# The first 23 tiles of score maxima of an attention and expert block: reduced by two engines instead of one, with the fills, value products and row stores around them moved

## The chip, the cores and the metric

The kernel runs on one core of a Trainium2 chip. The metric is the device time of one execution in microseconds, the median of several runs. One engine each is meant by TensorE (PE in the profile: matrix products and transposes), VectorE (DVE), ScalarE (ACT), GpSimd (POOL) and SyncE (SP, which here only issues DMAs). SBUF is the memory on the chip that all work from; PSUM is the one that TensorE writes.

## What is computed

```python
mod = (_silu(L0_c) @ L0_wmod).reshape(L0_c.shape[0], 6, 1, -1)
sa, ca, ga, sb, cb, gb = (mod[:, 0], mod[:, 1], mod[:, 2], mod[:, 3], mod[:, 4], mod[:, 5])
...
h = _layernorm(x, axis=-1) * (1 + ca) + sa
x = x + ga * _L0_attn_ref(h, ...)       # 16 heads of 8 columns, 1024 keys, rope on q and k
h = _layernorm(x, axis=-1) * (1 + cb) + sb
x = x + gb * _L0_ffn_ref(h, ...)        # 16 experts, the 4 best of a router
...
# inside the attention
q = apply_rope((x @ Wq.T + bq).reshape(B, T, H, D))
k = apply_rope((x @ Wk.T + bk).reshape(B, T, H, D))
scores = jnp.einsum('bthd,bshd->bhts', q, k) / np.sqrt(D).astype(x.dtype)
attn = jax.nn.softmax(scores, axis=-1)
out = jnp.einsum('bhts,bshd->bthd', attn, v).reshape(B, T, C)
```

x is 2 x 1024 x 128, float32. Softmax needs the greatest score of each query over the 1024 keys of its head; that is the part that the change touches.

## The kernel before

**Layout.** The 2048 tokens are 4 blocks of TB = 512 queries (two to a batch), the 16 heads are 4 groups of HG = 4. A block with a head group is one step m, and there are 16 (NSTEP). q and k are cut into three bf16 parts each (high, middle, low) and go through DRAM (q_rows, k_rows), from where a step loads Qs and Ks: rows 0 to 47 of the partitions hold 8 columns x 6 terms for the first 512 keys, rows 64 to 111 the same for the other 512 keys, and two rows behind each (48, 49 and 112, 113) hold the shift (in Qs) and ones (in Ks). Three sets of Qs, Ks and Vs (NBUF) are used in turn.

**A step.** For each of 16 tiles r (a head and 128 queries) TensorE computes the scores of 128 queries against 1024 keys, two products of 48 rows into the two halves of bank_m (max_tile, line 1412), and VectorE takes the maximum of all 1024 (maxima, line 1110; tensor_reduce, negated). There are two such places in PSUM (bank_m[0] and bank_m[1]), and tile r waits until the maximum of tile r - 2 is done. GpSimd cuts the 16 maxima into two bf16 parts (split_shift, line 746), VectorE turns them (turn_shift, line 1116), SP sends them through DRAM into Qs (bring_shift, line 442), and then TensorE computes the transposed scores with the shift in them (score), ScalarE the exponentials (act_step, line 894), and TensorE their products with Vs.

**What runs ahead.** TensorE and VectorE work on maxima 23 tiles ahead of the exponentials: all 16 of step 0 and SKEW = 7 of step 1 are done before pe_step(0) begins (lines 1581 to 1601). These 23 are called the fill here. Tiles are counted from 0 through all steps, so tile 23 is the first in pe_step(0). In a step n, TILES_AT says at which of its 32 units each further tile stands; tile (2, 0), the first that needs the Qs and Ks of step 2, is at unit 19. VectorE's order in step n is maxima of n + 1, one of n + 2, turn_shift(n + 1), six more of n + 2 (dve_step, line 1139).

**Before the fill.** GpSimd fills constants and two Vs with zeros, then computes rstd of the first layer norm; VectorE normalises x, TensorE transposes it, ScalarE applies the modulation (hT), TensorE projects (project), VectorE ropes (rope, line 1076), ScalarE makes the high and middle parts (first_parts, middle_parts), GpSimd the rests and the low parts (take_rest, low_parts, lines 690 to 715). Part k is of block k // 2, keys for even k and queries for odd. SP stores the rows as they come and loads those of step 0 (lines 546 to 581), and TensorE waits for rope_half, staged[0] and first_heads. While the fill runs, TensorE also makes the values (project_v) and does products that nobody reads (keep_busy); ScalarE evicts the values and then issues nine DMAs that store the rows of batch 1 (store_rows, line 888).

**Order around the change.** Each engine runs its instructions in the written order and waits on semaphores. GpSimd's loop over m is stage_v, cut_weights(m) (splits expert weights of raw_w, which SP loads with load_raw), divide_early, split_shift(m + 1), in this order (lines 773 to 794). SP's order after the maxima of step 0 is bring_shift(0), stage(2), load_raw(0), a wait for all row stores, bring_shift(1) (lines 594 to 599).

## Time and profile before

| | us |
|---|---|
| median of 3 runs | 566.79 |
| lowest and highest | 566.56, 567.84 |
| the profiled execution | 566.08 |
| its span in the profile | 564.3 |

| engine | busy us | share of the span | instructions |
|---|---|---|---|
| TensorE | 538.7 | 95% | 4155 |
| VectorE | 525.8 | 93% | 757 |
| ScalarE | 467.8 | 83% | 827 |
| GpSimd | 163.5 | 29% | 210 |

The attention takes the first 340 us or so, the experts the rest. Busy shares are means over stages with different limits. "Busy" of TensorE is modelled, since matmuls overlap. In the timelines, a row with x14 stands for 14 instructions in a row, its second number is the time that they take together, and brackets at its end give the idle time of that engine just before it and what ended it.

### The profile page before, as it was taken

The numbers are of one execution on the slowest core, as the hardware profiler recorded it, in microseconds if no ns is written. First come the engines' busy times: TensorE is split into PE (matmuls) and PEld (weight loads), VectorE is DVE, ScalarE is ACT, GpSimd is POOL, SyncE is SP. The second block draws the span as 40 slices with busy tenths as digits, with TensorE's granted clock in tenths as the row PEclk, the third lists the DMA queues.
The fourth block names the chain that finished last, engine by engine and source line by source line (L and its number), as shares of the span: only waits on it lengthen the run. The fifth ranks groups of instructions, "written<-read, shape, count | busy, mean of one in ns | idle before, by whom it ended". The sixth has DMA issues, their size and how long they took to land.

```text
span 564.3 us, 11567 instructions
## 1 busy us (share of the span) xinstructions
PE 538.7 (95%) x4155; PEld 267.6 (47%) x4155; DVE 525.8 (93%) x757; ACT 467.8 (83%) x827; POOL 163.5 (29%) x210
## 2 busy tenths in 40 slices
PE   4869999999999999999999999899999999999997
PEld 3436522222222222222222224467887788778885
DVE  8989999999999999999999996589899999989996
ACT  2641499999999999999999996777887899979996
POOL 2676105422446244224422445000070010000000
PEclk9979999999999999999999999999999999999999
DMA  6279431453244324532442253033631359522332
GB/s 213 50 188 313 99 91 29 113 114 89 44 98 115 92 42 97 114 93 43 96 116 89 49 164 118 2 118 113 197 96 56 120 150 307 151 77 93 100 88 76
DMA packets 53426, 62.28 MB, mean 110 GB/s; under 512 B 7388, under 2 KB 35340, under 8 KB 53368
## 3 DMA queue, kind: packets, MB, share of 16 engines
q1 hardware_dynamic: 50920, 58.39, 38.8%
q10 hardware_dynamic: 2448, 3.15, 1.5%
q8 instruction: 33, 0.54, 0.4%
q14 instruction: 25, 0.20, 0.1%
HBM read 45.20 MB, written 16.25 MB: 109 GB/s over the span
## 4 chain that ended last, share of the span: by engine, by line
PE 76%; DVE 12%; ACT 6%; issue 2%; POOL 1%; DMA 1%; SPq 0%; DVEq 0%; ACTq 0%; POOLq 0%
PE bank_o L1446 25%; PE bank_e L1428 14%; PE bank_m L1418 10%; DVE g_sb L1310 5%; PE bank_m L1622 3%; PE bank_m L1624 3%; PE bank_m L1623 3%; ACT g_hi L991 3%; DVE g_lo L1318 3%; PE bank_e L1635 3%; PE bank_e L1632 3%; PE bank_e L1633 2%; PE bank_e L1513 2%; PE bank_o L1455 2%; ACT oT L914 1%
## 5 line engine op out<-in xcount | busy, mean ns | idle before, releaser
L1113 DVE TENSOR_REDUCE neg_max<-bank_m 128x1 f32<-128x1024 f32 x256 | 295.3, 1218 | 6.3 <-PE bank_m L1418 3.1
L907 ACT ACTIVATE prob<-bank_e 128x512 f32<-128x512 f32 x480 | 259.6, 598 | 34.0 <-PE bank_e L1428 28.3
L1446 PE MATMUL bank_o<-prob,Vs 128*32 128x256 f32 (+1 forms) x1968 | 158.1, 399 | 0.9
L1418 PE MATMUL bank_m<-Ks,Qs 48*128 48x512 bf16 x512 | 127.2, 385 | 5.6 <-DMA Ks<-k_rows 3.9
L1428 PE MATMUL bank_e<-Qs,Ks 50*128 50x512 bf16 x480 | 125.7, 384 | 0.3 <-ACT prob L907 0.3
L991 ACT CAST g_hi<-g_sb 128x512 fp32r<-128x512 f32 x128 | 78.5, 625 | 19.7 <-DVE g_sb L1310 15.4
L1318 DVE TENSOR_TENSOR g_lo<-g_sb,g_hi 128x512 fp32r<-128x512 f32 x128 | 83.2, 691 | 6.3 <-ACT g_hi L991 1.3
L977 ACT ACTIVATE g_sb<-bank_m,bias 128x512 f32<-128x512 f32 x128 | 84.3, 687 | 3.8 <-PE bank_m L1624 3.8
L1446 PEld LDWEIGHTS bank_o<-prob,Vs 128*32 128x32 f32 x1968 | 40.8, 108 | 96.8 <-ACT prob L907 81.9
L1310 DVE TENSOR_TENSOR g_sb<-g_sb,cb 128x512 f32<-128x512 f32 x124 | 80.6, 691 | 5.3 <-ACT g_sb L977 4.1
L1428 PEld LDWEIGHTS bank_e<-Qs,Ks 50*128 50x128 bf16 x480 | 26.9, 93 | 99.3 <-ACT prob L907 97.1
L1622 PE MATMUL bank_m<-h_hi,w_hi 128*128 128x512 f32 x128 | 51.0, 398 | 0.0
L1624 PE MATMUL bank_m<-h_hi,w_lo 128*128 128x512 f32 x128 | 49.9, 390 | 0.0
L1623 PE MATMUL bank_m<-h_lo,w_hi 128*128 128x512 f32 x128 | 49.9, 390 | 0.0
L741 POOL TENSOR_TENSOR Vs<-v_all,bv_sb 128x256 f32<-128x256 f32 x16 | 11.6, 725 | 130.1 <-PE bank_o L1446 130.0
L759 POOL TENSOR_TENSOR rden_p<-sums_sb,neg_one 128x16 f32<-128x16 f32 x14 | 40.8, 2914 | 2.4 <-ACT sums_sb L920 2.4
L1632 PE MATMUL bank_e<-g_hi,w_hi 128*128 128x512 f32 x96 | 38.1, 397 | 1.0 <-ACT g_hi L991 1.0
L1635 PE MATMUL bank_e<-g_lo,w_hi 128*128 128x512 f32 x96 | 38.0, 395 | 0.0
L1633 PE MATMUL bank_e<-g_hi,w_lo 128*128 128x512 f32 x96 | 37.4, 390 | 0.0
L1418 PEld LDWEIGHTS bank_m<-Ks,Qs 48*128 48x128 bf16 x512 | 26.3, 95 | 9.4 <-issue 7.0
L1622 PEld LDWEIGHTS bank_m<-h_hi,w_hi 128*128 128x128 f32 x128 | 24.0, 188 | 7.0 <-issue 2.0
L1624 PEld LDWEIGHTS bank_m<-h_hi,w_lo 128*128 128x128 f32 x128 | 24.0, 188 | 5.1
(183 smaller groups left out, 516.4 us busy)
## 6 DMA issues: line engine op xcount, KB each, us to landing
cb<-comb_rows SPq DMA_DIRECT2D x62, 256.0 KB, 3.3
Qs<-q_rows SPq DMA_DIRECT2D x32, 192.0 KB, 3.9
Ks<-k_rows SPq DMA_DIRECT2D x31, 192.0 KB, 4.5
raw_w<-in_w SPq DMA_DIRECT2D x32, 128.0 KB, 2.7
high_rows<-high_w SPq DMA_DIRECT2D x16, 256.0 KB, 2.0
low_rows<-low_w SPq DMA_DIRECT2D x16, 256.0 KB, 2.7
w_hi<-high_rows SPq DMA_DIRECT2D x16, 256.0 KB, 4.2
w_lo<-low_rows SPq DMA_DIRECT2D x16, 256.0 KB, 4.8
```

What stands on the lines that cost most here:

```text
L907: act.activation(prob[:, at:at + wide, :], bank_e[:, bank * TB:(bank + wide) * TB].rearrange("p (a t) -> p a t", t=TB), ACT.Exp, scale=flo ...
L977: act.activation(g_sb[:, q, c, :], bank_m[q][:, c * TB:(c + 1) * TB], ACT.Gelu, bias=bias[p][:, c:c + 1]).then_inc(gelu_ok, 1)
L991: act.copy(g_hi[:, q, c, :], g_sb[:, q, c, :]).then_inc(ghi_ok, 1)
L1113: dve.tensor_reduce(neg_max[q][:, r:r + 1], bank_m[r % 2][:, :], AX.X, ALU.max, negate=True).then_inc(max_ok, 1)
L1310: dve.tensor_tensor(g_sb[:, q, c, :], g_sb[:, q, c, :], weights, ALU.mult).then_inc(gc_ok, 1)
L1318: dve.tensor_tensor(g_lo[:, q, c, :], g_sb[:, q, c, :], g_hi[:, q, c, :].bitcast(F32), ALU.subtract).then_inc(glo_ok, 1)
L1418: mm = pe.matmul(bank_m[r % 2][:, half * TB:(half + 1) * TB], Qs[q][rows, hh, t * P:(t + 1) * P], Ks[q][rows, hh, :], start=True, stop=True)
L1428: pe.matmul(bank_e[:, bank * TB:(bank + 1) * TB], Ks[p][rows, hh, at * P:(at + 1) * P], Qs[p][rows, hh, :], start=True, stop=True).then_in ...
L1446: mm = pe.matmul(bank_o[hh * VW:(hh + 1) * VW, cols], Vs[p][:, half * (KT // 2) + at, hh, :], prob[:, (phase * UNITS + u) % RING, cols], s ...
L1622: pe.matmul(bank, w_hi[p][:, 0, chunk], h2_hi[:, cols], start=True, stop=False)
L1623: pe.matmul(bank, w_hi[p][:, 0, chunk], h2_lo[:, cols], start=False, stop=False)
L1624: pe.matmul(bank, w_lo[p][:, 0, chunk], h2_hi[:, cols], start=False, stop=True).then_inc(h_mm, 1)
```

## The change

Seven things are changed together; the steps of the attention from tile 23 on and the experts are as they were.

- **Maxima of the fill.** For the first 23 tiles (NFILL) TensorE makes two other products: the scores A of the first 512 keys from 48 rows, and B - A, the other 512 keys' scores less the first's, in one product of 112 rows, against diff_k. Rows 0 to 47 of diff_k are the negated keys of the first half (negate_keys, by VectorE), rows 64 to 111 the keys of the other half, rows 32 to 63 zeros except where keys stand. ScalarE computes relu(B - A) from PSUM into over (take_over), and VectorE computes -(A + relu(B - A)) and its minimum over 512 columns, which is the negated maximum. In the compiled program that is two instructions, the second reads the accumulator.
- **Fills.** GpSimd fills rows 32 to 63 of Qs0, diff_k0, Qs1 and diff_k1 (HG heads, HG / 2 for the last) and Vs0 (from VectorE) ahead of rstd. The fills of ones in Vs move from behind the last low part to the middle of the parts.
- **Values.** TensorE does project_v(0) and (1) and ten unread products ahead of the first tile, then project_v(2) and (3) behind tiles 1 and 3, and one unread product instead of three behind the other tiles. ScalarE's order of parts, evictions and take_over is written out by hand.
- **Stores.** ScalarE's nine row stores go to SP, three (keys) ahead of bring_shift(0) and six (queries) behind it; the six loads of constants go behind stage(2). ScalarE waits for the stores at unit 18 of step 0.
- **Gates.** GpSimd's ten small gate rows go from ahead of split_shift(0) to m = 2.
- **Loads.** SP loads the other half of step 0's keys into diff_k0 first and into Ks0 later, and a part of step 1's into diff_k1.
- **Parts.** q_part and k_part become one tensor for each batch.

```diff
+            sp.wait_ge(diff_zero, 2 * B)
             sp.wait_ge(ones_set, 1)
...
             for hh in range(HG):
-                sp.dma_start(Ks[0][HALF:HALF + ROWS, hh, :],
+                sp.dma_start(diff_k[0][HALF:HALF + ROWS, hh, :],
...
             stage(sp, 1, 1)
+            sp.dma_start(diff_k[1][HALF:HALF + ROWS, :, :],
...
+            sp.dma_start(Ks[0][HALF:HALF + ROWS, :, :],
...
+            sp.wait_ge(part_lo, 2 * NBLK)
+            for part in range(3):
+                store_keys(sp, 1, slice(0, H * D), part, slice(0, T), rows_late)
+            bring_shift(sp, 0, 0)
+            for part in range(3):
+                for n in range(2, NBLK):
+                    store_queries(sp, n, slice(0, H * D), part, rows_late)
+            stage(sp, 2, 2)
             sp.dma_start(wo_sb[:, :], woT).then_inc(in_consts, 16)
...
             sp.dma_start(b2_sb[:, :], b2).then_inc(in_late, 16)
-            bring_shift(sp, 0, 0)
-            stage(sp, 2, 2)
             load_raw(sp, 0)
...
+            pool.wait_ge(const_ok, 4)
+            for m in range(B):
+                pool.memset(Qs[m][HALF // 2:HALF, :, :], 0.0).then_inc(diff_zero, 1)
+                pool.memset(diff_k[m][HALF // 2:HALF, :, :], 0.0).then_inc(diff_zero, 1)
+            pool.wait_ge(diff_zero, 2 * B)
+            pool.memset(Vs[0][:, :, :, :], 0.0).then_inc(zeroed, 1)
             pool.memset(Vs[1][:, :, :, :], 0.0).then_inc(zeroed, 1)
...
             for k in range(2, 2 * NBLK):
+                if k == NBLK + 1:
+                    pool.wait_ge(zeroed, N_ZEROED)
+                    for p in range(NBUF):
+                        pool.memset(Vs[p][:, :, :, D:D + 1], 1.0).then_inc(vones_ok, 1)
                 take_rest(k)
...
-            gates()
             split_shift(0)
             for m in range(NSTEP):
+                if m == 2:
+                    gates()
...
+            def take_over(g):
+                act.wait_ge(max_mm, g + 1)
+                wait(act, max_ok, g - NOVER + 1)
+                act.activation(over[g % NOVER][:, :], bank_m[g % 2][:, TB:2 * TB], ACT.Relu).then_inc(max_over, 1)
...
-            store_rows(act, 1, slice(0, H * D), rows_late)
...
+                    if n == 0 and u == RING - 6:
+                        act.wait_ge(rows_late, 16 * N_STORES)
...
+                if g < NFILL:
+                    dve.wait_ge(max_over, g + 1)
+                    dve.tensor_tensor_reduce(out=over[g % NOVER][:, :], in0=bank_m[r % 2][:, 0:TB], in1=over[g % NOVER][:, :], scale=-1.0,
+                                             scalar=3.0e38, op0=ALU.add, op1=ALU.min,
+                                             accum_out=neg_max[q][:, r:r + 1]).then_inc(max_ok, 1)
...
+            def negate_keys(m, hh):
+                dve.tensor_scalar(diff_k[m][0:ROWS, hh, :], Ks[m][0:ROWS, hh, :], -1.0, None, ALU.mult).then_inc(diff_ok, 1)
...
+                    pe.matmul(bank_m[r % 2][:, 0:TB], Qs[q][0:ROWS, hh, t * P:(t + 1) * P], Ks[q][0:ROWS, hh, :],
+                              start=True, stop=True)
+                    pe.wait_ge(diff_ok, m * HG + hh + 1)
+                    pe.matmul(bank_m[r % 2][:, TB:2 * TB], Qs[q][0:HALF + ROWS, hh, t * P:(t + 1) * P],
+                              diff_k[m][0:HALF + ROWS, hh, :], start=True, stop=True).then_inc(max_mm, 1)
...
+            project_v(0)
+            project_v(1)
+            keep_busy(10, bank_s[0])
...
-                if r in (2, 4, 6, 8):
-                    project_v(r // 2 - 1)
-                elif r > 8:
-                    keep_busy(3, bank_s[0])
+                if r in (1, 3):
+                    project_v(2 + r // 2)
+                elif r > 3:
+                    keep_busy(1, bank_s[0])
```

GpSimd's first instructions before, from its constants to the first rest (rstd twice):

```order
L678 MEMSET neg_one 128x16
L679 MEMSET e_base 128x64
L681 MEMSET Vs 128x1024
L682 MEMSET Vs 128x1024
L688 ISA
L688 TENSOR_TENSOR rstd<-veps,neg_half 128x8 x2
L696 TENSOR_TENSOR rest<-roped,k_part 128x512
```

and now:

```order
L703 MEMSET neg_one 128x16
L704 MEMSET e_base 128x64
L709 MEMSET Qs 32x2048
L710 MEMSET diff_k 32x2048
L709 MEMSET Qs 32x2048
L710 MEMSET diff_k 32x1024
L712 MEMSET Vs 128x1024
L713 MEMSET Vs 128x1024
L714 MEMSET Vs 128x1024
L720 ISA
L720 TENSOR_TENSOR rstd<-veps,neg_half 128x8 x2
L728 TENSOR_TENSOR rest<-roped,k_part 128x512
```

Five fills stand in front of rstd that did not, four of them of bf16.

SP's queue before, around the first bring_shift (L446 and L450); L404 stores queries, L417 and L425 are stage, L456 and L458 raw_w:

```order
L404 DMA q_rows<-q_part 128x512
L588 DMA wo_sb<-in_woT 128x128
L589 DMA bo_sb<-in_bo 128x128
L590 DMA rw_sb<-in_router_w 128x16
L591 DMA rb_sb<-in_router_b 128x16
L592 DMA b_sb<-in_b1T 128x32
L593 DMA b_sb<-in_b 16x128
L446 DMA shift_rows<-shift_T 4x32x32
L450 DMA Qs<-shift_rows 2x2048 x2
L417 DMA Qs<-q_rows 48x4x512
L425 DMA Ks<-k_rows 48x4x512
L417 DMA Qs<-q_rows 48x4x512
```

and now from the shift on (behind the last row shown come five more constants and raw_w):

```order
L457 DMA shift_rows<-shift_T 4x32x32
L461 DMA Qs<-shift_rows 2x2048 x2
L422 DMA q_rows<-q_part 384x1x512 x2
L422 DMA q_rows<-q_part 128x2x512 x2
L422 DMA q_rows<-q_part 128x512 x2
L428 DMA Qs<-q_rows 48x4x512
L436 DMA Ks<-k_rows 48x4x512
L428 DMA Qs<-q_rows 48x4x512
L436 DMA Ks<-k_rows 48x4x512
L615 DMA wo_sb<-in_woT 128x128
```

Twelve DMAs, six stores and six constants, now stand between the shift of step 0 and raw_w that did not.

ScalarE's order now, from the high part of block 2's queries to the exponentials (L874 first_parts, L880 middle_parts, L893 values, L900 take_over, L960 exponentials):

```order
L874 CAST q_part<-roped 128x512
L893 COPY v_all<-bank_o 128x512
L880 CAST q_part<-rest 128x512
L874 CAST k_part<-roped 128x512
L893 COPY v_all<-bank_e 128x512
L900 ACTIVATE over<-bank_m 128x512
L880 CAST k_part<-rest 128x512
L874 CAST q_part<-roped 128x512
L900 ACTIVATE over<-bank_m 128x512 x2
```

Before, no instruction of ScalarE stood between TensorE's tile and VectorE's maximum; now there is one for each tile, and the last parts and evictions stand among them.

## Rows read from the trace of the kernel before

**Rows 1.** Busy time by stretch, core 0: us, then each engine's busy us, PEclk, DMA.

```profile
34.60:39.00 4.40, 3.38 (x14) 2.07 (x14) 3.49 (x3) 0.85 (x2) 2.85 (x3) 0.50 0.88 259
82.00:102.00 20.00, 19.77 (x216) 5.26 (x208) 19.77 (x19) 19.05 (x38) 7.06 (x9) 1.00 0.40 92
```

**Rows 2.** Timeline of VectorE: start us, us, then line, operation, tiles and idle time before.

```profile
64.28 2.42 DVE L1113 TENSOR_REDUCE neg_max<-bank_m 128x1 f32<-128x1024 f32 x2 [1.13 <-PE bank_m L1418]
...
75.96 0.20 DVE L1119 STREAM_TRANSPOSE shift_T<-shift_parts 128x32 bf16<-128x32 bf16 x1
76.19 18.57 DVE L1113 TENSOR_REDUCE neg_max<-bank_m 128x1 f32<-128x1024 f32 x16
...
94.98 18.57 DVE L1113 TENSOR_REDUCE neg_max<-bank_m 128x1 f32<-128x1024 f32 x16
```

**Rows 3.** The same view of GpSimd, first 15 us.

```profile
1.04 0.95 POOL L681 MEMSET Vs<- 128x1024 f32 x1
1.93 0.95 POOL L682 MEMSET Vs<- 128x1024 f32 x1
7.45 1.64 POOL L688 TENSOR_TENSOR rstd<-veps,neg_half 128x8 f32<-128x8 f32 x1 [4.57 <-DVE veps L1044]
```

**Rows 4.** The same view of VectorE, first 12 us.

```profile
1.82 1.76 DVE L1032 MEMSET ones_row<- 2x2048 bf16 x1 [0.36 <-issue]
3.75 0.91 DVE L1033 MEMSET Vs<- 128x1024 f32 x1 [0.16 <-issue]
4.77 1.65 DVE L1038 BATCH_NORM_STATS2 stats<-x_sb 128x6 f32<-128x128 f32 x8
...
9.12 2.14 DVE L1049 TENSOR_SCALAR xn<-x_sb,mv,rstd 128x128 f32<-128x128 f32 x8 [0.84 <-POOL rstd L688]
```

**Rows 5.** The timeline of all engines, from the last projections to the first maxima.

```profile
30.16 0.61 PE L1410 MATMUL bank_e<-wmod_sb,silu_w 128*128 128x128 f32 x4
...
31.55 0.61 ACT L839 CAST q_part<-roped 128x512 bf16<-128x512 f32 x1
...
32.52 1.15 POOL L696 TENSOR_TENSOR rest<-roped,q_part 128x512 f32<-128x512 f32 x1
...
34.64 1.04 PE L1418 MATMUL bank_m<-Ks,Qs 48*128 48x512 bf16 x4 [3.87 <-DMA Ks<-k_rows]
...
39.86 16.17 DVE L1113 TENSOR_REDUCE neg_max<-bank_m 128x1 f32<-128x1024 f32 x14 [1.08 <-PE bank_m L1418]
```

**Rows 6.** The line of the rope's sum: count, duration ns min/median/max, first and last start.

```profile
L1094 DVE TENSOR_TENSOR roped<-rope_a,rope_b x8: 692/1080/1691, 16.0 to 32.9; 128x512 f32<-128x512 f32 x8
```

**Rows 7.** Timeline of TensorE at the end of the first maxima.

```profile
61.49 0.39 PE L1418 MATMUL bank_m<-Ks,Qs 48*128 48x512 bf16 x2
...
62.67 0.39 PE L1428 MATMUL bank_e<-Qs,Ks 50*128 50x512 bf16 x1
...
63.64 0.60 PE L1418 MATMUL bank_m<-Ks,Qs 48*128 48x512 bf16 x2
```

**Rows 8.** Timeline of GpSimd, step 0 and the start of step 1.

```profile
66.87 0.61 POOL L509 TENSOR_TENSOR high_w<-raw_w,ones_w 128x256 fp32r<-128x256 f32 x1 [10.76 <-DMA raw_w<-in_w]
...
74.99 0.22 POOL L750 TENSOR_TENSOR shift_parts<-neg_max,ones_w 128x16 bf16<-128x16 f32 x1 [5.32 <-DVE neg_max L1113]
...
85.94 0.73 POOL L741 TENSOR_TENSOR Vs<-v_all,bv_sb 128x256 f32<-128x256 f32 x1 [10.43 <-PE bank_o L1446]
```

**Rows 9.** Timeline of SP's queue: DMA issues.

```profile
42.87 2.20 SPq L404 DMA_DIRECT2D q_rows<-q_part  x3
...
48.78 1.25 SPq L593 DMA_DIRECT2D b_sb<-in_b  x1
...
62.60 0.44 SPq L458 DMA_DIRECT2D raw_w<-in_w  x1
```

**Rows 10.** ScalarE's issues of L404, ns min/median/max; landing of raw_w (L458), us.

```profile
L404 ACTq DMA_DIRECT2D q_rows<-q_part x6: 587/910/1365, 46.7 to 54.1; - x6
...
DMA to landing us min/median/max: 2.3/2.6/4.7
```

More of the change, by code:

```diff
@@ L201, in block_program @@
         with ExitStack() as cutting:
-            q_part = cutting.enter_context(nc.sbuf_tensor("q_part", [P, 3, NBLK, TB], BF16))
-            k_part = cutting.enter_context(nc.sbuf_tensor("k_part", [P, 3, NBLK, TB], BF16))
+            cutting.enter_context(nc.sbuf_tensor("first_places", [P, FIRST_PLACES, TB], F32))
+            over = [cutting.enter_context(nc.sbuf_tensor(f"over{i}", [P, TB], F32)) for i in range(NOVER)]
+            diff_k = [cutting.enter_context(nc.sbuf_tensor(f"diff_k{i}", [P, h, TB], BF16)) for i, h in enumerate((HG, HG // 2))]
+            q_part, k_part = [], []
+            for b in range(B):
+                q_part.append(cutting.enter_context(nc.sbuf_tensor(f"q_part{b}", [P, 3, 2, TB], BF16)))
+                k_part.append(cutting.enter_context(nc.sbuf_tensor(f"k_part{b}", [P, 3, 2, TB], BF16)))
         prob = sba("prob", [P, RING, TB])
@@ L404, in store_queries @@
             eng.dma_start(q_rows[n, heads, Q_ROWS[part], :],
-                          q_part[heads, part, n, :].unsqueeze(1).broadcast_to([count, terms, TB])).then_inc(done, 16)
-        def store_rows(eng, b, heads, done):
-            for part in range(3):
-                store_keys(eng, b, heads, part, slice(0, T), done)
-                for j in range(2):
-                    store_queries(eng, 2 * b + j, heads, part, done)
+                          q_part[n // 2][heads, part, n % 2, :].unsqueeze(1).broadcast_to([count, terms, TB])).then_inc(done, 16)
         def stage_queries(sp, m, p, half):
@@ L695, in take_rest @@
                 wait(pool, part_lo, k - 3)
-                pool.tensor_tensor(rest[:, n % 2, w, :], roped[:, n % 2, w, :], (q_part, k_part)[w][:, 0, n, :],
+                pool.tensor_tensor(rest[:, n % 2, w, :], roped[:, n % 2, w, :], (q_part, k_part)[w][n // 2][:, 0, n % 2, :],
                                    ALU.subtract).then_inc(part_rest, 1)
@@ L701, in low_parts @@
                 n, w = k // 2, 1 - k % 2
-                part = (q_part, k_part)[w]
+                part = (q_part, k_part)[w][n // 2]
                 pool.wait_ge(part_rest, k + 1)
                 pool.wait_ge(part_mid, k + 1)
-                pool.tensor_tensor(part[:, 2, n, :], rest[:, n % 2, w, :], part[:, 1, n, :],
+                pool.tensor_tensor(part[:, 2, n % 2, :], rest[:, n % 2, w, :], part[:, 1, n % 2, :],
                                    ALU.subtract).then_inc(part_lo, 1)
@@ L715, in _ @@
             low_parts(2 * NBLK - 1)
-            pool.wait_ge(zeroed, N_ZEROED)
-            for p in range(NBUF):
-                pool.memset(Vs[p][:, :, :, D:D + 1], 1.0).then_inc(vones_ok, 1)
-            pool.wait_ge(vones_ok, NBUF)
             def gates():
@@ L875, in _ @@
             middle_parts(3)
-            for k in range(2 * B, 2 * NBLK):
-                first_parts(k)
-                middle_parts(k)
-                if k == 2 * NBLK - 2:
-                    values(0)
-            for n in range(1, NBLK):
-                values(n)
-            act.wait_ge(part_hi, 4 * B)
-            act.wait_ge(part_mid, 4 * B)
-            act.wait_ge(part_lo, 4 * B)
-            store_rows(act, 1, slice(0, H * D), rows_late)
+            first_parts(4)
+            middle_parts(4)
+            first_parts(5)
+            values(0)
+            middle_parts(5)
+            first_parts(6)
+            values(1)
+            take_over(0)
+            middle_parts(6)
+            first_parts(7)
+            take_over(1)
+            take_over(2)
+            values(2)
+            middle_parts(7)
+            take_over(3)
+            take_over(4)
+            values(3)
+            for g in range(5, NFILL):
+                take_over(g)
             for k in range(3):
@@ L1225, in weigh @@
                                   ALU.mult).then_inc(comb_ok, 1)
+            dve.wait_ge(staged[0], 48)
+            negate_keys(0, 0)
             for r in range(MAXU):
                 maxima(0, 0, r)
+                if r + 1 < HG:
+                    negate_keys(0, r + 1)
+                if r == MAXU - 4:
+                    dve.wait_ge(staged[1], 64)
+                    for hh in range(HG // 2):
+                        negate_keys(1, hh)
             maxima(1, 1, 0)
```

43 lines of the change are left out of this document (30 added, 13 removed).

## Prediction

> **What bounds the kernel now.** I read the busy time by stretch first: from 82 to 102 us, a steady stretch of the attention, VectorE is busy 19.77 us, ScalarE 19.05 [rows 1]. TensorE shows 19.77 too, but its ends are modelled, so this view does not choose. The timeline of VectorE does: 16 maxima take 18.57 us in one piece, the next piece begins 18.79 us later (76.19, 94.98), and between them stands only the transpose, with no wait noted [rows 2]. One maximum costs 1.155 us, a step 16 x 1.155 + 0.31 = 18.79 us. VectorE has nothing spare from tile 23, the first of step 0, at 64.28 [rows 2], to the end of the attention. What the change gains or loses before 64.28 therefore arrives at the end whole, and so does any stall of VectorE behind it. The feed-forward stage is untouched. The case is decided in the first 80 us.
>
> **Edit 1, the fills on GpSimd.** Ahead of its first rstd GpSimd now has 2048, 2048, 2048 and 1024 bf16 elements per partition to fill (Qs0, diff_k0, Qs1, diff_k1) and Vs0, 1024 f32, which VectorE had. Today two fills of 1024 f32 start at 1.04 and 1.93, then GpSimd is idle until rstd at 7.45 [rows 3], and VectorE normalises behind that at 9.12 [rows 4]. What does a bf16 fill cost? On VectorE 2048 bf16 take 1.76 us and 1024 f32 take 0.91: 0.83 ns for each element more, and nothing for its bytes [rows 4]. GpSimd's pace is 0.89 us for 1024 [rows 3], so 7168 / 1024 x 0.87 = 6.1 us (between the two), three Vs fills 2.7, two added waits 0.1 each: 1.04 + 6.1 + 2.7 + 0.2 = 10.0. **Rstd starts 2.5 us late.** Were zeros filled by four bytes, 6.1 would be 3.0, the last fill would end at 6.9, ahead of 7.45, and the delay would be 0; the other end is 3.0 us, with 0.35 for a wait. I take 2.5, as the bf16 row is the nearest.
>
> Beside this stands a rule of the Trainium skill (VectorE: DVE Perf Modes, Zero memsets can be issued as uint32): a fill takes a cycle per element whatever its type, and a zero fill issued as 32-bit words halves the elements. The two VectorE rows agree with its first half; by its second half this term would be 0 and the forecast 2.5 us lower.
>
> Nothing absorbs the delay. The code makes the normalised x, the transposes, hT, the projections and the ropes each wait for the one before, and VectorE ends its wait for rstd and starts at once [rows 4]. The fill that VectorE loses was hidden: it ended at 4.66, and the statistics start at 4.77, when x has landed [rows 4]. SP's new wait for the fills ends near 7.3, about where its stores of ones begin today. Up to the last rope all moves by 2.5. Below I use the old clock and add the 2.5 at the end.
>
> **Edit 2, how the maxima start.** Today the first tile starts at 34.64, when its keys have landed. Now TensorE first does two value products (about 1.16 each) and ten filler products (about 0.29 each): 30.77 + 2.3 + 2.9 = 36.0 [rows 5]. ScalarE's queue is behind too: first_parts(5) at 31.55, values(0), middle_parts(5) after a rest of GpSimd that ended at 33.67 and now ends 0.27 later for the fills of ones in front of it, first_parts(6), values(1), and at 36.75 take_over(0). Up to take_over(5) stand ten entries of some 0.6 us, 5.9 us, and 0.7 of waits for GpSimd's rest(7) and for a value product. The negations of keys run on VectorE beside GpSimd's last parts, and such a neighbour has a price: roped takes 0.69 us at best, 1.08 in the median and 1.69 at worst [rows 6]. I give the three negations 0.4 together (0 to 2). Take_over(5) starts at 43.7, its maximum ends at 45.1; today VectorE, at tile 3 from 39.86, is done with tile 5 at 43.3 [rows 5].
>
> **Edit 3, the pace of the 23 tiles.** VectorE's own share falls from 1.155 us to about 0.69 (roped, also 128x512) and a second, small instruction that reads the accumulator, 0.08 to 0.2 (the transpose of 0.20 is the nearest small row [rows 2]). But a PSUM bank now goes through three engines before it can be refilled. Tile start to the reader 0.64 today (63.64 to 64.28 [rows 2, 7]), for ScalarE, which reads only the second product, I take 0.73; Relu 0.60, as the copies and casts of 512 [rows 5]; hand-over 0.05; VectorE 0.77; hand-over 0.10: 2.25 us for a bank, two banks, **1.12 us a tile**. Bounds 1.01 (0.64 and a Relu of 0.55) and 1.23 (sum 0.75, read-out 0.2, hand-overs 0.17). Against 1.155 tiles 6 to 22 gain 0.6 us. Tile 22 starts at 44.1 + 16 x 1.12 = 62.0, today at 61.49. One filler product instead of three behind it brings the first score 0.6 us later and not 1.18, at 62.6 against 62.67 [rows 7], and tile 23 reaches VectorE at 64.3, against 64.28. **The fill gains 0**, from -1.9 (pace 1.01) to +2. The value and filler products taken out were in VectorE's shade: nothing.
>
> **Edit 4, the queue of SP.** VectorE's turn_shift(1) waits for GpSimd's split_shift(1), and that stands behind cut_weights(0), which waits for raw_w. Today raw_w's second half is issued at 62.60, GpSimd starts on it at 66.87, and has 5.32 us to spare in front of the maxima at 74.99 [rows 8, 9]; VectorE turns at 75.96 [rows 2]. Now SP issues, between bring_shift(0) and raw_w, six query stores that were ScalarE's and the six constants that stood earlier. Turn_shift(0) comes at 57.45 (tile 16: 44.1 + 11.2 + 2.15), both copies of the shift are issued at 60.25 (2.6 later, 0.2 for the start). Six stores 4.4 (three took 2.20 [rows 9]; 3.5 to 5.5 by 0.587 or 0.910 each [rows 10]), stage(2) 2.6 (1.8 at 0.44 an issue, as the last in the rows, 3.3 with two as long as 1.25), six constants 4.0 (2.8 at 0.47 each to 4.9, as today, from the end of the stores at 45.07 to 50.03), and half a microsecond: raw_w's second half at 71.8 [rows 9]. It arrives after 3.5 (2.6, the median, to 4.3, today's) [rows 8 to 10], GpSimd needs 2.8 for its four rows of some 0.7 and 0.55 for the split: 78.6. VectorE wants it at 75.96. **A stall of 2.7 us, from 0 to 6**, and VectorE has no slack for it.
>
> The other moves have cover. ScalarE waits for the stores at unit 18, about 72.8, and they have landed by about 70. TensorE wants stage(2) at unit 19, about 73, landed by 71.5; beyond 0.8 us of lateness VectorE would stand still as well. The shift of step 0 lands at about 61.8, wanted at 62.6. The gates, ten short GpSimd rows, go where it waits 10.43 us for TensorE [rows 8]. ScalarE had nothing else to do when it issued the stores.
>
> **Sum.** 2.5 + 0 + 2.7 = +5.2 us. The profiled execution took 566.08 us (span 564.3): 571.3. The median of the runs, 566.79, is 0.7 above it, so I forecast 572.0 for the median.
>
> **Rivals.** (a) Zero fills by four bytes: edit 1 costs 0, the stall stays, 569.5. For it: half the bytes. Against: VectorE's bf16 fill. (b) raw_w in time, with everything in edit 4 at its low end, 75.2: no stall, 569.3. For it: the key stores are done by then, so the DMA engines are less loaded than today. (c) Neither: 566.8. (d) **Faster**: in the loop of the fill the hand-overs overlap better than I count, and VectorE's own 0.77 us sets the pace. Its place is tiles 6 to 22, its price 17 x 0.35 = 6.0 us. With both delays it gives 566.0; with raw_w in time, 572.0 - 6.0 - 2.7 = 563.3, and from a pace of 0.90 down that is faster. Against: a bank cannot be refilled before its maximum is done, and there are two. (e) TensorE's clock. The granted clock was 0.50 of 2.4 GHz in 34.6 to 39 [rows 1], behind an idle time of 3.87 us [rows 5]. With one filler per tile TensorE works about 0.75 of every 1.12 us; if it fell to 1.2 GHz a tile would start 0.43 later, 0.21 per tile, 3.7 us: 575.7. Against: no gap longer than 0.4 us.
>
> **Chances.** Forecast 0.50, (a) 0.13, (b) 0.17, (c) 0.07, (d) 0.05, (e) 0.08. The range leaves out (d), part of (c) and the far end of (e): 567.0 to 577.0, with both delays at their bounds in it. A measurement of this kernel can tell 0.2%, 1.1 us, from no change. Slower by more 0.80 (forecast, (e), nearly all of (a) and (b)), same 0.12, faster 0.08.
>
> **What would show it.** Edit 1: rstd at 10.0, the normalised x at 11.6. Edit 2: VectorE's first maximum at about 40 on the new clock. Edit 3: maxima 1.1 us apart, with idle time in front that ScalarE ends, and the first score at 65.1. Edit 4: idle time of VectorE in front of the second transpose, ended by GpSimd, whose high_w waits for raw_w. I am wrong if a fill of Qs takes under 1 us, if that transpose has no idle time in front, or if the maxima are under 0.9 apart.

## The result, and the profile after

| | before | after |
|---|---|---|
| median of 10 runs, us | 566.62 | 570.35 |
| profiled execution, us | 566.08 | 570.68 |
| its span, us | 564.3 | 568.9 |

The ratio of the times is 1.0058, with a 95% interval of 1.0038 to 1.0077; the medians differ by 3.7 us, against 5.2 forecast. Two of the ten runs after, of 579 and 583 us, were in a slower state; the ratio is of means without such runs, the medians in this document keep them, and without these two the median after is 569.96, 3.3 us above before. A second set of runs of the same kernel, with the experiments below, gave 570.53 and 1.0050 (1.0031 to 1.0069).

The timeline of GpSimd answers to [rows 3].

```profile
1.16 1.80 POOL L709 MEMSET Qs<- 32x2048 bf16 x1
...
10.15 1.66 POOL L720 TENSOR_TENSOR rstd<-veps,neg_half 128x8 f32<-128x8 f32 x1
```

A bf16 fill costs by its elements on GpSimd too: 2048 take 1.80 us. Rstd starts at 10.15 in place of 7.45, and no idle time stands in front of it any more. TensorE, next in the chain, in the same view:

```profile
13.11 1.09 PE L1449 MATMUL bank_o<-id_f,xn 128*128 128x128 f32 x4 [2.49 <-DVE xn L1101]
...
15.29 9.31 PE L1459 MATMUL bank_m<-hT,wqk_sb 128*128 128x512 f32 x16
...
40.37 0.37 PE L1491 MATMUL bank_m<-Ks,Qs 48*128 48x512 bf16 x1 [1.28 <-DMA diff_k<-k_rows]
```

The first projections (sixteen products) take 9.31 us. In the profile of the kernel before they took less:

```profile
12.58 7.72 PE L1386 MATMUL bank_m<-hT,wqk_sb 128*128 128x512 f32 x16
```

So the last rope's sum starts at 37.18 us in place of 32.9 (32.89 in the timeline, [rows 6]), 4.3 later where 2.5 was forecast. The difference of 9.31 and 7.72 comes back in the experiments. VectorE's timeline, to be laid beside [rows 2] and the last row of [rows 5]; the row at 47.90 is tile 5:

```profile
37.18 1.51 DVE L1146 TENSOR_TENSOR roped<-rope_a,rope_b 128x512 f32<-128x512 f32 x1
...
41.73 0.69 DVE L1168 CUSTOM_DVE_ANT_0 over<-bank_m,over 128x512 f32<-128x512 f32 x1 [1.88 <-ACT over L900]
...
47.90 0.69 DVE L1168 CUSTOM_DVE_ANT_0 over<-bank_m,over 128x512 f32<-128x512 f32 x1 [0.28 <-ACT over L900]
...
64.20 0.69 DVE L1168 CUSTOM_DVE_ANT_0 over<-bank_m,over 128x512 f32<-128x512 f32 x1 [0.50 <-ACT over L900]
64.81 0.08 DVE L1168 DVE_READ_ACCUMULATOR2_ANT neg_max<- 128x1 f32 x1
65.13 0.69 DVE L1168 CUSTOM_DVE_ANT_0 over<-bank_m,over 128x512 f32<-128x512 f32 x1 [0.23 <-ACT over L900]
...
66.33 0.69 DVE L1168 CUSTOM_DVE_ANT_0 over<-bank_m,over 128x512 f32<-128x512 f32 x1 [0.50 <-ACT over L900]
...
67.42 2.41 DVE L1173 TENSOR_REDUCE neg_max<-bank_m 128x1 f32<-128x1024 f32 x2 [0.39 <-PE bank_m L1499]
...
81.10 0.21 DVE L1183 STREAM_TRANSPOSE shift_T<-shift_parts 128x32 bf16<-128x32 bf16 x1 [1.91 <-POOL shift_parts L785]
81.24 18.29 DVE L1173 TENSOR_REDUCE neg_max<-bank_m 128x1 f32<-128x1024 f32 x16
...
99.75 18.57 DVE L1173 TENSOR_REDUCE neg_max<-bank_m 128x1 f32<-128x1024 f32 x16
```

A shared maximum is 0.69 us and 0.08 for the accumulator, and the second starts 0.61 after the first, so both are done after 0.69. Two tiles fill 2.13 us (64.20 to 66.33), with idle times of 0.23 and 0.50 that ScalarE ends: 1.065 a tile. Tile 23, the first maximum that VectorE takes alone, starts 3.14 late against 64.28 [rows 2], so the fill took back about 1.15 of the 4.3. Then comes a new wait of 1.91 us in front of the second transpose, which GpSimd ends. GpSimd and SP show where it is from. GpSimd's timeline, which answers to [rows 8]:

```profile
77.80 0.61 POOL L520 TENSOR_TENSOR high_w<-raw_w,ones_w 128x256 fp32r<-128x256 f32 x1 [17.08 <-DMA raw_w<-in_w]
```

SP's queue, with [rows 9]:

```profile
62.80 0.56 SPq L461 DMA_DIRECT2D Qs<-shift_rows  x2
63.40 4.71 SPq L422 DMA_DIRECT2D q_rows<-q_part  x6
68.14 1.46 SPq L428 DMA_DIRECT2D Qs<-q_rows  x1
...
71.11 0.44 SPq L615 DMA_DIRECT2D wo_sb<-in_woT  x1
...
74.43 0.43 SPq L469 DMA_DIRECT2D raw_w<-in_w  x1
```

Between the shift and raw_w stand 4.7 us of query stores, 3.0 of stage(2) and 2.9 of constants. Raw_w is taken up 3.4 us after its last issue, GpSimd's four rows and the split follow, and VectorE, done with its maxima at 79.19 (81.10 less 1.91), waits. The second transpose is 5.14 late, the maxima of the next step (99.75 against 94.98 [rows 2]) 4.77, and the span 4.6: of the stall some 0.4 comes back around the sixteen maxima in between, 18.29 us in place of 18.57.

The granted clock in the fill, from the busy time by stretch (us, then each engine's busy us, PEclk, DMA), with [rows 1]:

```profile
40.00:50.00 10.00, 8.17 (x41) 4.76 (x41) 5.76 (x17) 6.98 (x13) 6.87 (x7) 1.00 0.81 197
50.00:60.00 10.00, 8.61 (x38) 4.61 (x38) 6.67 (x21) 5.37 (x9) 0.41 (x3) 1.00 0.93 272
```

It holds at 1.00, with TensorE idle for 1.4 to 1.8 of 10 us.

### The profile page after: what moved, and what is told of

Read it like the earlier page. It is cut to its first block, busy times and chain, and to the rows that moved or that the text cites. A ratio compares the mean times of both kernels' runs of the same rounds, so it can differ in the third digit from the quotient of the medians.

```text
span 568.9 us, 11597 instructions
## 1 busy us (share of the span) xinstructions
PE 540.4 (95%) x4129; PEld 266.7 (47%) x4129; DVE 518.9 (91%) x785; ACT 481.0 (85%) x850; POOL 170.6 (30%) x215
## 4 chain that ended last, share of the span: by engine, by line
PE 71%; DVE 11%; ACT 7%; POOL 3%; issue 3%; SPq 2%; DMA 2%; ACTq 0%; POOLq 0%; DVEq 0%
PE bank_o L1527 24%; PE bank_e L1509 13%; PE bank_m L1499 8%; DVE g_sb L1383 5%; PE bank_m L1708 3%; PE bank_m L1710 3%; PE bank_m L1709 3%; ACT g_hi L1044 3%; DVE g_lo L1391 3%; PE bank_e L1721 3%; PE bank_e L1718 3%; PE bank_e L1719 2%; PE bank_o L1536 2%; ACT oT L967 1%; SPq L422 1%
## 5 line engine op out<-in xcount | busy, mean ns | idle before, releaser
L960 ACT ACTIVATE prob<-bank_e 128x512 f32<-128x512 f32 x480 | 259.2, 597 | 19.5 <-PE bank_e L1509 13.4
L1173 DVE TENSOR_REDUCE neg_max<-bank_m 128x1 f32<-128x1024 f32 x233 | 268.4, 1215 | 3.6 <-PE bank_m L1499 0.6
L1499 PE MATMUL bank_m<-Ks,Qs 48*128 48x512 bf16 x466 | 117.2, 380 | 1.1 <-DVE neg_max L1173 1.1
L520 POOL TENSOR_TENSOR high_w<-raw_w,ones_w 128x256 fp32r<-128x256 f32 x32 | 19.7, 615 | 24.3 <-DMA raw_w<-in_w 24.3
```

What stands on the lines that cost most here:

```text
L960: act.activation(prob[:, at:at + wide, :], bank_e[:, bank * TB:(bank + wide) * TB].rearrange("p (a t) -> p a t", t=TB), ACT.Exp, scale=flo ...
L1173: dve.tensor_reduce(neg_max[q][:, r:r + 1], bank_m[r % 2][:, :], AX.X, ALU.max, negate=True).then_inc(max_ok, 1)
L1499: mm = pe.matmul(bank_m[r % 2][:, half * TB:(half + 1) * TB], Qs[q][rows, hh, t * P:(t + 1) * P], Ks[q][rows, hh, :], start=True, stop=True)
```

## The experiments

All times are medians. The kernel before took 566.6 to 567.0 in the comparisons, and each ratio is to it, with its 95% interval.

**1 to 4: the two costs, and TensorE's slow start**

*Fills by four bytes.*

```diff
-                pool.memset(Qs[m][HALF // 2:HALF, :, :], 0.0).then_inc(diff_zero, 1)
-                pool.memset(diff_k[m][HALF // 2:HALF, :, :], 0.0).then_inc(diff_zero, 1)
+                pool.memset(Qs[m][HALF // 2:HALF, :, :].bitcast(F32), 0.0).then_inc(diff_zero, 1)
+                pool.memset(diff_k[m][HALF // 2:HALF, :, :].bitcast(F32), 0.0).then_inc(diff_zero, 1)
```

> GpSimd writes the zeros of Qs and diff_k as 4-byte elements, half as many, all else as in the changed kernel (570.3 us against 566.6 before). Theory: the fills cost their 2.7 us and, behind the 2.5 us for which TensorE then idles ahead of its first transposes, 1.2 us more in project(0) at half pace; with half as many elements rstd starts near 7.3, xn near 9.1, the first roped at 16.0, and the time is 566.5 (565.8 to 567.3). Rival: the fills cost no more than their 2.7 and the slow products something of their own: 567.7. Rival: the start is hidden by the waits of the hand-over to the attention: 570.3, no change.

Measured: 567.34, ratio 0.9997 (0.9983 to 1.0011). GpSimd's timeline:

```profile
1.16 0.94 POOL L709 MEMSET Qs<- 32x1024 f32 x1
...
7.31 1.65 POOL L720 TENSOR_TENSOR rstd<-veps,neg_half 128x8 f32<-128x8 f32 x1 [0.17 <-DVE veps L1096]
```

A fill of Qs takes 0.94 and no longer 1.80, and rstd waits for VectorE again. The time is 3.0 us less than after. The first rival (567.7) is nearer than the theory (566.5): the fills cost their own delay, and little more. The rule of the Trainium skill that the prediction set beside this term (VectorE: DVE Perf Modes, Zero memsets can be issued as uint32) is stated there for VectorE; by these two profiles it holds on GpSimd too.

*raw_w ahead of the query stores.*

```diff
             bring_shift(sp, 0, 0)
+            load_raw(sp, 0)
             for part in range(3):
                 for n in range(2, NBLK):
                     store_queries(sp, n, slice(0, H * D), part, rows_late)
...
             sp.dma_start(b2_sb[:, :], b2).then_inc(in_late, 16)
-            load_raw(sp, 0)
```

> The two loads of raw_w are issued on SP right behind the shift's three, ahead of the six query stores; all else as in the changed kernel. Theory: high_w waited for raw_w alone, so turn_shift(1) starts its 1.9 us earlier and the time is 568.5 (568.0 to 569.2). Rival: the stores and stage(2) come 0.9 us later and step 1's maxima on tile set 2 or ScalarE's wait for the rows take the gain: 570 or more.

Measured: 568.19, ratio 1.0018 (1.0005 to 1.0030), 2.2 us less than after. GpSimd's timeline, and then VectorE's:

```profile
65.55 0.61 POOL L520 TENSOR_TENSOR high_w<-raw_w,ones_w 128x256 fp32r<-128x256 f32 x1 [5.34 <-DMA raw_w<-in_w]
```

```profile
78.61 0.20 DVE L1183 STREAM_TRANSPOSE shift_T<-shift_parts 128x32 bf16<-128x32 bf16 x1
```

GpSimd has raw_w 12 us sooner, and nothing is noted in front of the transpose. No wait for stage(2) or the stores, 0.9 us later, has come up in its place.

*Both.*

> Both edits at once: 4-byte zeros, and raw_w ahead of the query stores. Theory: the two costs lie one behind the other on one chain and add: 570.3 - 3.8 - 1.8 = 564.7 (564.0 to 565.6), faster than before. Rival: with the fill's start 3.8 us earlier the next wait at turn_shift(1) (the stores of image 1, the shift rows) comes up and part of it stays: 566 or more.

Measured: 565.98, ratio 0.9972 (0.9956 to 0.9989). It is faster than before, but not as fast as the theory said (564.7). The time is the rival's, the cause is not: no wait stands in front of the second transpose. What is slow in its one profile (566.04 us) stands at TensorE:

```profile
12.52 9.16 PE L1459 MATMUL bank_m<-hT,wqk_sb 128*128 128x512 f32 x16
```

The first projections are as slow as in the changed kernel (9.16 and 9.31), though TensorE did not idle in front of them here. That spoke against my reason for them.

*Eight products of the identity in the idle time.*

```diff
             pe.wait_ge(in_ident, 16)
+            for i in range(8):
+                pe.matmul(bank_s[1][:, 0:P], id_f[:, :], id_f[:, :], start=True, stop=True)
             transpose_x(0)
```

> TensorE does eight products of the 128 x 128 identity with itself, into a bank that nobody reads, between its products of wmod_sb and the first transposes; all else as in the changed kernel. Theory: project(0) ran at half pace because TensorE had idled 2.5 us ahead of it; with that idle filled it runs at 0.43 us a product, the first roped comes 1.2 us earlier, and the time is 569.1 (568.6 to 569.6). Rival: the slow products have another cause (their operands, the order of the loads): no change, 570.3.

Measured: 568.61, ratio 1.0029 (1.0013 to 1.0044), 1.7 us less than after and at the edge of the theory's range; its reason, the idle time, falls further down. TensorE's timeline:

```profile
10.48 3.72 PE L1472 MATMUL bank_e<-id_f 128*128 128x128 f32 x16
14.03 0.61 PE L1449 MATMUL bank_o<-id_f,xn 128*128 128x128 f32 x4
...
15.66 7.10 PE L1459 MATMUL bank_m<-hT,wqk_sb 128*128 128x512 f32 x16 [0.59 <-ACT hT L867]
```

The transposes begin 0.9 later than without, but take 0.61 us for four where they took 1.09, and the projections take 7.10. The long times are a matter of the clock, as the weight loads say too: in the profiles without these products they are first some 0.86 and then 0.43 us apart, a factor of two (1.2 against 2.4 GHz). In the changed kernel the step falls at about 19.7 us:

```profile
18.84 0.34 PEld L1459 LDWEIGHTS bank_m<-hT,wqk_sb 128*128 128x128 f32 x1 [0.52 <-issue]
19.69 0.22 PEld L1459 LDWEIGHTS bank_m<-hT,wqk_sb 128*128 128x128 f32 x1 [0.52 <-issue]
20.15 0.19 PEld L1459 LDWEIGHTS bank_m<-hT,wqk_sb 128*128 128x128 f32 x1 [0.24 <-issue]
```

The granted clock in the view by stretch reads 1.00 there all the same, so it does not show this.

**5 to 8: the sharing, and what limits it**

*All three edits at once.*

> The three edits at once: 4-byte zeros, raw_w ahead of the query stores, and the eight products of the identity ahead of the first transposes. With the first two alone the time was 566.0 and project(0) still ran its first four or so weight loads 0.86 us apart. Theory: TensorE's low clock at project(0) is what was left there, so this gives 566.0 - 1.7 = 564.3 (563.6 to 565.2) and weight loads 0.43 us apart from 12.6 us on. Rival: with no idle ahead of the transposes the products change nothing: 566.0.

Measured: 567.11, ratio 0.9999 (0.9986 to 1.0012): 1.1 us slower than with two, where the theory said 1.7 faster. The error was mine. With the small fills there is no idle time left to fill; the eight products take 3.6 us at the low clock, and the transposes begin at 14.01 where they began at 10.39. The projections do take 7.10 us, but that gives back less. All four kernels of this part carry these products, so they are compared with each other.

*The maxima by VectorE alone again.*

```diff
-NFILL = MAXU + SKEW
+NFILL = 0
...
-                sp.dma_start(diff_k[0][HALF:HALF + ROWS, hh, :],
+                sp.dma_start(Ks[0][HALF:HALF + ROWS, hh, :],
...
-            dve.wait_ge(staged[0], 48)
-            negate_keys(0, 0)
...
-                    keep_busy(1, bank_s[0])
+                    keep_busy(3, bank_s[0])
```

with the other negations, take_over and the two added loads out as well.

> As the kernel with the three edits (expected 564.3), but the first 23 maxima are again taken by VectorE alone from two products of 48 rows, with no negations, no work of ScalarE, no difference's product and its loads back in Ks[0], and three unread products after each tile; the moved stores and loads stay. Theory: the sharing gives the fill nothing: 23 tiles at 1.17 us against 1.065 are 2.4 us more, the negations (0.9 at the start, 1.4 between) and the later first maximum (0.9 for ScalarE's part) that go are 2.3 to 3.2 less, so 564.0 (563.2 to 564.8). Rival: the negations lie beside waits and only the first counts: 566.0.

Measured: 568.49, ratio 1.0018 (1.0004 to 1.0033), 1.4 us slower than with the sharing: the rival, short of its 1.7. VectorE's timeline of this kernel:

```profile
38.96 19.72 DVE L1161 TENSOR_REDUCE neg_max<-bank_m 128x1 f32<-128x1024 f32 x17 [1.36 <-PE bank_m L1481]
...
66.93 2.42 DVE L1161 TENSOR_REDUCE neg_max<-bank_m 128x1 f32<-128x1024 f32 x2 [1.13 <-PE bank_m L1481]
```

and of the one with three edits:

```profile
39.29 0.69 DVE L1168 CUSTOM_DVE_ANT_0 over<-bank_m,over 128x512 f32<-128x512 f32 x1 [1.11 <-ACT over L900]
...
65.07 2.41 DVE L1173 TENSOR_REDUCE neg_max<-bank_m 128x1 f32<-128x1024 f32 x2 [0.39 <-PE bank_m L1501]
```

The sharing begins only 0.3 us later, although a negation and ScalarE's part precede it, and ends 1.9 sooner; from the last rope to tile 23 it is 29.6 us for 31.2. My 2.3 to 3.2 for those counted work that lies in waits anyway.

*The product of 112 rows first.*

```diff
-                    pe.matmul(bank_m[r % 2][:, 0:TB], Qs[q][0:ROWS, hh, t * P:(t + 1) * P], Ks[q][0:ROWS, hh, :],
-                              start=True, stop=True)
                     pe.wait_ge(diff_ok, m * HG + hh + 1)
                     pe.matmul(bank_m[r % 2][:, TB:2 * TB], Qs[q][0:HALF + ROWS, hh, t * P:(t + 1) * P],
-                              diff_k[m][0:HALF + ROWS, hh, :], start=True, stop=True).then_inc(max_mm, 1)
+                              diff_k[m][0:HALF + ROWS, hh, :], start=True, stop=True).then_inc(max_first, 1)
+                    pe.matmul(bank_m[r % 2][:, 0:TB], Qs[q][0:ROWS, hh, t * P:(t + 1) * P], Ks[q][0:ROWS, hh, :],
+                              start=True, stop=True).then_inc(max_mm, 1)
...
-                act.wait_ge(max_mm, g + 1)
+                act.wait_ge(max_first, g + 1)
...
                     dve.wait_ge(max_over, g + 1)
+                    dve.wait_ge(max_mm, g + 1)
```

> As the kernel with the three edits, but of each of the first 23 tiles the product of 112 rows goes first, with a semaphore of its own on which ScalarE starts, and the product of 48 rows second. Theory: each bank's round of 2.13 us for two tiles is products, ScalarE's 0.60, VectorE's 0.77 and the handing over between them, one behind the other, so ScalarE's earlier start by one product of 0.32 takes 0.16 off a tile: 0.16 x 20 = 3.2, 561.1 (560.3 to 562.5). Rival: the pace is VectorE's own with its waits for one semaphore, and nothing moves: 564.3. Rival: the fill is shorter, but the stores of image 1 or the shift come late in turn: 563.

Measured: 565.24, ratio 0.9965 (0.9951 to 0.9979), 1.9 us less than the kernel with three edits. VectorE's timeline:

```profile
49.49 0.69 DVE L1170 CUSTOM_DVE_ANT_0 over<-bank_m,over 128x512 f32<-128x512 f32 x1 [0.25 <-ACT over L901]
...
50.45 0.69 DVE L1170 CUSTOM_DVE_ANT_0 over<-bank_m,over 128x512 f32<-128x512 f32 x1 [0.26 <-ACT over L901]
```

The pace is 0.96 and even, in place of 0.93 and 1.20 in turn. It was the round of a bank that set 1.065, and not VectorE's own work.

*Separate waits, three buffers.*

```diff
-NOVER = 2
-FIRST_PLACES = 7
+NOVER = 3
+FIRST_PLACES = 6
...
+                    wait(pe, max_over, m * MAXU + r - 1)
                     pe.wait_ge(diff_ok, m * HG + hh + 1)
...
+                    wait(pe, max_ok, m * MAXU + r - 1)
                     pe.matmul(bank_m[r % 2][:, 0:TB], Qs[q][0:ROWS, hh, t * P:(t + 1) * P], Ks[q][0:ROWS, hh, :],
```

> As the last one, and the product of 112 rows of tile g + 2 waits only for ScalarE's part of tile g (max_over), not for the maximum, with three buffers of over in place of two (the third takes the place of one of the seven first places of prob). Theory: the round falls apart in two that overlap, and the pace goes to 0.85 to 0.9 us (VectorE's 0.77 and one handing over): 0.19 x 21 = 4.0, 560.3 (559.0 to 562). Rival: VectorE still waits for the product of 48 rows of the tile two on, which waits for its own maximum, and this gives what the order alone gives: 561.1. Rival: something behind the fill (stores, shift, raw_w) takes the gain: 563 or more.

Measured: 565.11, ratio 0.9957 (0.9940 to 0.9974), the same as the order alone within a few tenths. TensorE's timeline, and then the busy time by stretch:

```profile
49.59 0.38 PE L1496 MATMUL bank_m<-diff_k,Qs 112*128 112x512 bf16 x1
49.91 0.39 PE L1499 MATMUL bank_m<-Ks,Qs 48*128 48x512 bf16 x1
50.22 0.49 PE L1600 MATMUL bank_e<-xn,id_f 128*128 128x128 f32 x2
50.55 0.38 PE L1496 MATMUL bank_m<-diff_k,Qs 112*128 112x512 bf16 x1
```

```profile
50.00:60.00 10.00, 10.00 (x43) 4.33 (x43) 7.80 (x25) 6.42 (x11) 1.13 (x3) 1.00 0.72 247
```

0.32, 0.31 and 0.33 us for the three products of a tile are 0.96, the pace of VectorE, and TensorE has no idle time between them: by these rows it is the bound now, with the unread product a third of it. It was already with the order alone, where it is busy for 10.00 us of the same stretch, so nothing was left for the separate waits. No run shows the pace without this bound, as the one that takes the unread product out changes the clock.

**9 to 12: the best version, the unread product, the fills alone, and the same kernel again**

*The split kernel without the products of the identity.*

> As the kernel with the two products of a tile split and three buffers of over (565.1), but without the eight products of the identity at the start; 4-byte zeros and the early raw_w stay. Theory: with no idle ahead of the transposes those products cost more (the transposes began at 14.1 us in place of 10.4) than the faster project(0) gave back; the kernel with all three edits took 1.1 us more than that with two, so 564.0 (563.2 to 564.9). Rival: the 1.1 were chance: 565.1.

Measured: 564.11, ratio 0.9937 (0.9919 to 0.9955). **This beats both kernels**, by 2.9 us against before. The 1.1 us of the identity's products come again as 1.0.

*And without the unread products.*

```diff
                 if r in (1, 3):
                     project_v(2 + r // 2)
-                elif r > 3:
-                    keep_busy(1, bank_s[0])
...
                 max_tile(1, 1, r)
-                keep_busy(1, bank_s[0])
```

> As the last one, without the unread product after each of tiles 4 to 22. In the profile of the split kernel TensorE is busy 10.0 of 10 us in the fill, with 0.32, 0.32 and 0.31 us a tile for its three products, and the pace is 0.95. Theory: TensorE in order is now the bound, and the unread product is a third of it; without it the pace goes to VectorE's 0.77 and some handing over, 0.80 to 0.85, so 19 x 0.12 = 2.3 less: 561.7 (560.8 to 563). Rival: TensorE falls to the low clock with that idle time, and the products of 0.6 us put the pace back to 1.2 or more: 567 to 570. Rival: the pace is ScalarE's and VectorE's handing over, and nothing moves: 564.0.

Measured: 571.13, ratio 1.0056 (1.0033 to 1.0079), 7.0 us slower: the rival. The busy time by stretch, in a profiled execution that was the slowest of the eleven (573.77):

```profile
34.00:40.00 6.00, 4.59 (x26) 2.70 (x24) 3.71 (x9) 3.93 (x8) 5.40 (x6) 0.89 0.74 215
40.00:50.00 10.00, 10.00 (x24) 3.25 (x23) 5.30 (x17) 5.96 (x11) 3.65 (x4) 0.50 0.88 162
...
70.00:80.00 10.00, 10.00 (x56) 2.45 (x55) 6.12 (x5) 4.97 (x10) 0.00 (x0) 0.52 0.40 53
```

and in that of the version before it, with the unread products:

```profile
34.00:40.00 6.00, 4.52 (x23) 2.82 (x21) 3.53 (x9) 3.74 (x7) 5.33 (x6) 0.82 0.72 213
40.00:50.00 10.00, 10.00 (x44) 4.45 (x43) 6.49 (x19) 7.08 (x13) 3.43 (x4) 0.94 0.89 170
```

The clock is 0.50 of 2.4 GHz through the fill and for most of step 0 behind it. But it fell in both, at 38.7 and 37.9 us, behind 1.4 and 1.5 us in which TensorE waits for keys and ahead of the first product that was taken out (43.1). With the unread products it is 1.00 again from 42 us on; without them it stays at 0.50 until almost 80. Until 43 us both do the same work, so why it rose in one and not in the other by then is not shown. That its staying low is not chance, the other executions say: without these products the mean clock of all eleven is 0.979 or less, with them it is 0.994 or more in nine of ten. In the fill two products a tile, 0.55 and 0.53 apart, give 1.08 us, and tile 23 comes 4.1 us later than in the version before. As much again and more is lost behind the fill: the second transpose is 9.5 late (83.49 for 73.99), since from 70 to 80 VectorE is busy for 6.12 of 10 us, where it has nothing to spare. The price that I gave this rival, 567 to 570, was that of the fill alone and missed this.

*The kernel before with the fills alone.* GpSimd's four bf16 fills go into rows of Qs and Ks that are loaded later, and Vs0 moves from VectorE.

```diff
+            pool.wait_ge(const_ok, 4)
+            for m in range(B):
+                pool.memset(Qs[m][HALF // 2:HALF, :, :], 0.0).then_inc(diff_zero, 1)
+                pool.memset(Ks[m][HALF // 2:HALF, 0:(HG, HG // 2)[m], :], 0.0).then_inc(diff_zero, 1)
+            pool.wait_ge(diff_zero, 2 * B)
+            pool.memset(Vs[0][:, :, :, :], 0.0).then_inc(zeroed, 1)
...
-            dve.memset(Vs[0][:, :, :, :], 0.0).then_inc(zeroed, 1)
```

> The kernel before with one part of the change alone: GpSimd's four bf16 fills of the same shapes (into the 32 rows of Qs and Ks that the loads write later) and the fill of Vs0 moved from VectorE to GpSimd. Theory: rstd starts at 10.15 in place of 7.45, TensorE idles 2.5 us ahead of the transposes, project(0) runs its first four or five weight loads 0.86 us apart, and nothing before turn_shift(1) takes that up: 566.8 + 2.7 + 1.2 = 570.7 (569.5 to 571.3). Rival: the low clock at project(0) is chance and not the idle time's: 566.8 + 2.7 = 569.5 with one or two slow loads. Rival: the start is covered: 566.8.

Measured: 569.40, ratio 1.0042 (1.0024 to 1.0059), 2.4 us more than before: the rival that leaves the clock to chance. TensorE's timeline, behind an idle time of 2.58 us:

```profile
15.44 8.21 PE L1393 MATMUL bank_m<-hT,wqk_sb 128*128 128x512 f32 x16
```

*The changed kernel again.*

> The changed kernel itself again, for a second profile of it and a time beside the others. If the idle time of 2.5 us ahead of the transposes sets the low clock, its first four or five weight loads of project(0) are 0.86 us apart again; if it is chance, one or two. Time 570.3 (569.8 to 571).

Measured: 570.53, as given above. Its profiled execution took 568.97 us (span 567.2), and TensorE's timeline, and then VectorE's, read

```profile
15.30 7.79 PE L1459 MATMUL bank_m<-hT,wqk_sb 128*128 128x512 f32 x16
```

```profile
40.11 0.69 DVE L1168 CUSTOM_DVE_ANT_0 over<-bank_m,over 128x512 f32<-128x512 f32 x1 [1.76 <-ACT over L900]
...
65.80 2.42 DVE L1173 TENSOR_REDUCE neg_max<-bank_m 128x1 f32<-128x1024 f32 x2 [0.39 <-PE bank_m L1499]
...
79.43 0.21 DVE L1183 STREAM_TRANSPOSE shift_T<-shift_parts 128x32 bf16<-128x32 bf16 x1 [1.86 <-POOL shift_parts L785]
```

The same program, idle for the same 2.5 us in front, ran the same sixteen products in 7.79 us here and in 9.31 there. The weight loads show when the clock rose:

```profile
16.28 0.34 PEld L1459 LDWEIGHTS bank_m<-hT,wqk_sb 128*128 128x128 f32 x1 [0.52 <-issue]
16.92 0.19 PEld L1459 LDWEIGHTS bank_m<-hT,wqk_sb 128*128 128x128 f32 x1 [0.30 <-issue]
17.35 0.19 PEld L1459 LDWEIGHTS bank_m<-hT,wqk_sb 128*128 128x128 f32 x1 [0.24 <-issue]
```

That is about 16.7 us here, the gap of 0.64 being part slow and part fast, and 19.7 in the first profile: 3 us later, which at half the clock costs 1.5. The profiles together:

| what TensorE did ahead of the transposes | time of the first sixteen projections, us, one profile each |
|---|---|
| waited 2.5 us for xn | 9.31, 7.79 (the changed kernel twice), 8.80 (raw_w early), 8.21 (fills alone) |
| went straight on | 7.72 (before), 7.91 (fills by four bytes), 9.16 (both edits), 7.70 (best version), 8.18 (no unread products) |
| eight products of the identity | 7.10 or 7.11 in all five |

The first two lines overlap, so the theory that the idle time makes them slow falls. TensorE begins at the low clock, and the moment at which it rises differs from one execution to the next. The Trainium skill (TensorE: Matmul & The Clock Gate, What you observe) says as well that it varies between runs, by 0.5 us to either side; the two profiles of this kernel are 3 us apart, and the measurement decides. Nine profiles are too few to say that the idle time adds nothing.

## Why the prediction came out as it did

Direction and range held: slower by more than 0.2%, and 570.35 lies in 567 to 577. The difference was forecast 1.5 to 1.9 us too high (5.2 for 3.3 to 3.7). By its steps:

- **Edit 1** was right. Rstd started 2.7 late (forecast 2.5) and xn at 11.85 (11.6). Taken alone on the kernel before, the fills cost 2.4; taken out of the changed one, by four bytes, they gave 3.0. The further 1.6 us of the profile, between 7.72 and 9.31, was a draw of the clock's rise. I first took it for part of the cost, and the theories for the fills by four bytes, for both edits and for the fills alone, which counted 1.2 of it, came out 0.8 to 1.3 us off. Rival (a) failed as a forecast, but is what the edit can do.
- **Edit 2** had the first shared maximum right (forecast at about 40, and 40.11 in the second profile, 41.73 in the first with its 1.6 of slow projections), but the start as a whole too dear. From the last rope's sum to the end of tile 5 were 11.4 us (37.18 to 48.59) and 11.3 in the second profile, 12.2 by the forecast and 10.4 in the kernel before: it cost 1.0 and not 1.8. TensorE's value and filler products, by which I placed its first tile, were in cover: it waited 1.28 us for the keys behind them.
- **Edit 3 is where the sum failed most:** "The fill gains 0". The pace was 1.065 and not 1.12, inside the bounds, and from the last rope to tile 23 the kernel gained 1.15 us in one profile and 1.3 in the other: some 0.8 is the cheaper start, some 0.6 the 17 tiles behind it, and about 0.2 goes to a longer wait in front of tile 23. Taking the sharing out cost 1.4. Of the 0.12 that I had too much in a bank's round over its two tiles (2.25 against 2.13), 0.08 is VectorE, whose two instructions take 0.69 together and not 0.77, and the rest the last hand-over (0.06 for 0.10). The form, one round through three engines, was right: taking one product out of it brought 0.96.
- **Edit 4** was right in its mechanism, and mis-sized: 1.9 us for 2.7. From the first transpose to raw_w's second issue were 13.9 us for 14.35. The six constants took 2.85 where I took 4.0, the slow end of an issue, stores and stage(2) 0.3 to 0.4 more each. The other 0.3 of the difference are the way from raw_w to the transpose (6.7 for 6.8) and VectorE's own maxima in that time (18.6 for 18.5). Putting raw_w in front gave 2.2 us, and 1.4 on top of the small fills, so this move alone cost nearly as much as the fills.
- **"VectorE has no slack"** was nearly right: 0.4 of 5.1 us came back at the next sixteen maxima.

Checked by the medians: fills 2.4 to 3.0, raw_w 1.4 (on top of the small fills) to 2.2, the two edits together 4.4, sharing -1.4. That is 2.4 to 3.8, and 3.0 with the two together, where 3.3 to 3.7 was measured; what the other moves cost or gave by themselves was not measured. Of the rivals, (b) and (c) fell with the wait at 81.10. In (d) VectorE's own pace was not reached, nor in any variant: 0.96 was the best, with TensorE as the bound. (e) did not happen in either profile of the changed kernel; without the unread products the clock stayed low.

**Open:** how the moment of the clock's rise is set, and when it falls ahead of the first tile. In the best version's profile (564.62 us) it fell there, and of the 2.4 us by which the last rope was earlier than with the identity's products 0.4 were left at tile 23. But seven of its ten executions show a mean clock of 1.00, so this is no property of the version; products placed to have both were not tried.
